# Users and visual features rounded as one matrix, w2's quarters rounded later, and the early softmax's sums and products on GpSimd

## The chip, the cores and the metric

The kernel runs on one core of a Trainium2 chip. The metric is the device time of one execution in microseconds (us); lower is better.

## The reference, cut to what matters

A recommender scores 2048 rows. Each row has a user id (one of 125,000 embeddings of 64 numbers), four small categorical fields, a scale and 256 visual features. A factorization machine (`fm`) and a network of three layers are added, and a softmax over two classes closes it:

```python
vis = visual @ visu_w.T + visu_b                      # 256 -> 64
x = concatenate([embeddings.reshape(B, 5 * 64), vis]) # user, hour, gender, attribute, age, visual
x = relu(x @ w1.T + b1)                               # 384 -> 512
x = relu(x @ w2.T + b2)                               # 512 -> 512
x = x @ w3.T + b3                                     # 512 -> 2
return softmax(fm + x, axis=1)
```

## The kernel before, in words

The rows are worked in 8 groups of 256, each of two tiles of 128 rows. Every product is made of three TensorE passes in a rounded type: a number is split into a high part (rounded on ScalarE, names ending in `_hi`) and the rest (subtracted on VectorE, `_lo`); hi by hi, hi by lo and lo by hi are added in PSUM. So every matrix that is computed in the kernel goes TensorE, ScalarE, VectorE, TensorE before it can be used again.

The four small fields need no matrix of inputs: their tables are multiplied by the first layer's weights once at the start (`fold`), and a row picks its sums by a 0/1 matrix (`hot_scaled`). What remains as a true input of layer 1 is one 128x256 matrix per group, `xa_hi` and `xa_lo`: 64 partitions of visual features (`project`, L701, six matmuls into `ps_xa`) and 64 partitions of user embeddings. The users come by an indirect DMA on GpSimd's queue (L285, one per tile, 128 rows of 64) into `user_rows`, with rows on partitions, and must be transposed. Before, ScalarE copies each group's users into the right half of a 128-wide zeroed buffer (`pad_copy`, L328, `user_pad`); TensorE transposes the two 128x128 squares (`transpose_users`, L714) into another bank or the other half of the bank (`user_bank`), where the users land on partitions 64 to 127; then ScalarE rounds the visual half (L339) and the user half (L347) apart, and VectorE takes the rest of each apart (L519, L525). For group 0 the order is written out by hand: the visual half of `xa` is rounded early, then the first layer's user and visual weights (`w1_raw`), then w2's quarters 0 to 3 (`w2_split`, L393, 128x512 each), with the padded copy of the users and the rounding of the user half between them, and both halves of the first hidden layer (`hidden_hi`, L377) before the last quarter. VectorE runs the same order a step later (L582 to L596).

From then on TensorE has a fixed order: for each group layer 2 of its first tile, table lookups for the factorization machine (`lookups`, L750), layer 1 of the next group, layer 2 of its second tile, and transpose and projection of the group after that (L863 to L870). Layer 2 leaves a tile's 128x512 hidden values in one of four PSUM banks (`ps_l2`); VectorE multiplies them by the two rows of w3 and sums (`output_dots`, L540, two instructions on 512 columns per tile).

At the end the first 14 tiles (`ALONE` = 14) have their softmax made together on VectorE and ScalarE (L651 to L660: add, maximum, subtract, exponent on ScalarE, sum, reciprocal, product), between the dots of tile 13 and those of tile 14. Then follow the dots of tile 14, its own two-class softmax (`alone_shift`, `alone_probs`), and the dots of tile 15, whose layer 2 is computed in two halves of 256 columns (L680 to L694). GpSimd at this point has only the sums and squares of the factorization machine (L308 to L316). SyncE waits for three signals on `probs_done` and writes the result out.

`keep_warm` (L807) are matmuls on zeros whose results are never used. `link` (L484) makes VectorE wait for its own instruction's semaphore before the next.

Of the kernel before, what the change touches and what calls it, by code (L numbers as in the profile page):

```python
# [4 lines left out]
P = 128  # L5
# [5 lines left out]
EMB = 64  # L11
# [23 lines left out]
def rec_program(nc, visual, user_ids, lookup_inputs, scale_cols, user_emb, fm_user, hidden1_w, fold_w,  # L35
# [10 lines left out]
    with ctx:  # L46
# [55 lines left out]
        user_pad = sb("user_pad", [P, 2, TILES_PER_GROUP, P])  # L102
# [66 lines left out]
        pad_zeroed = sem("pad_zeroed")  # L169
# [18 lines left out]
        pad_ready = sem("pad_ready")  # L188
# [8 lines left out]
        projected = sem("projected")  # L197
        transposed = sem("transposed")
# [17 lines left out]
        exp_done = sem("exp_done")  # L216
        alone_low = sem("alone_low")
# [11 lines left out]

        def vis_part(g):  # L230
            return ps_xa[0:EMB, 0:GROUP]

        def user_bank(g):

            return ps_fm[:, 0:GROUP] if g == 0 else ps_xa[:, GROUP:2 * GROUP]
# [46 lines left out]
        def _(pool):  # L282
# [8 lines left out]
            nc.gpsimd.memset(visw_hi[:, :, EMB:P], 0.0)  # L291
            nc.gpsimd.memset(visw_lo[:, :, EMB:P], 0.0).then_inc(visw_zeroed, 1)
            nc.gpsimd.memset(user_pad[:], 0.0).then_inc(pad_zeroed, 1)
# [23 lines left out]

        @block.scalar
        def _(act):
# [8 lines left out]
            def pad_copy(g, parity):  # L328
                act.wait_ge(user_in[g], 16 * TILES_PER_GROUP)
                nc.scalar.activation(user_pad[:, parity, :, EMB:P], user_rows[:, tiles(g), :],  # L330
                                     ACT.Copy).then_inc(pad_ready, 1)

# [4 lines left out]
            def vis_inputs_hi(g, parity):  # L337
                act.wait_ge(projected, g + 1)
                nc.scalar.activation(r(xa_hi[0:EMB, parity, :]), vis_part(g), ACT.Identity,  # L339
                                     bias=visb[0:EMB, 0:1]).then_inc(xa_hi_done, 1)  # L340

            def user_inputs_hi(g, parity):
                if g == 0:
                    act.wait_ge(transposed, 1)
                else:
                    act.wait_ge(projected, g + 1)
                nc.scalar.activation(r(xa_hi[EMB:P, parity, :]), user_bank(g)[EMB:P, :],  # L347
                                     ACT.Copy).then_inc(xa_hi_done, 1)
# [54 lines left out]
            nc.scalar.activation(r(visw_hi[:, :, 0:EMB]), visw, ACT.Copy).then_inc(visw_hi_done, 1)  # L403
# [18 lines left out]
            pad_copy(1, 1)  # L422
            round_scale(1, 1)
            user_inputs_hi(1, 1)
            vis_inputs_hi(1, 1)
# [10 lines left out]
            pad_copy(2, 0)  # L436
# [10 lines left out]
            for g in range(1, GROUPS - 2):  # L447
                parity = g % 2
                user_inputs_hi(g + 1, 1 - parity)
                vis_inputs_hi(g + 1, 1 - parity)  # L450
# [4 lines left out]
                pad_copy(g + 2, parity)  # L455
# [5 lines left out]
            user_inputs_hi(GROUPS - 1, 1)  # L461
            vis_inputs_hi(GROUPS - 1, 1)
# [18 lines left out]
        def _(dve):  # L481
# [35 lines left out]
            def vis_inputs_lo(g, parity, rounded):  # L517
                dve.wait_ge(xa_hi_done, rounded)
                nc.vector.scalar_tensor_tensor(out=r(xa_lo[0:EMB, parity, :]), in0=vis_part(g),  # L519
                                               scalar=visb[0:EMB, 0:1], in1=xa_hi[0:EMB, parity, :],  # L520
                                               op0=ALU.add, op1=ALU.subtract).then_inc(xa_lo_done, 1)
# [158 lines left out]
            for half in range(2):  # L680
# [12 lines left out]
                if not half:  # L693
                    alone_probs(0)  # L694
# [269 lines left out]
```

## Time and profile before

| | |
|---|---|
| three runs | 94.36, 94.8 and 95.14 us, median 94.8 |
| the profiled execution | 94.4 us |
| its span in the profile | 92.6 us |
| TensorE busy | 85.0 us (92%), 490 matmuls |
| VectorE busy | 67.7 us (73%) |
| ScalarE busy | 49.4 us (53%) |
| GpSimd busy | 39.1 us (42%) |
| TensorE's granted clock, mean | 0.994 |

The span runs from the first to the last instruction; the execution's own time is 1.8 us more. In a timeline the first number is the start in us from the span's start, the second the duration; with "x2" the second covers both from the first's start to the last's end. PE is TensorE, PEld its weight load, DVE VectorE, ACT ScalarE, POOL GpSimd. A matmul's end is modelled, so successive matmuls overlap in the rows and the distance between their starts is what one costs. Buffer numbers are left out of names: `w_hi` is `w1_hi` or `w2_hi`, `ps_l` one of the four banks of layer 2.

### The profile page before, as it was taken

How to read it: one execution, taken by the hardware profiler on the slowest of the kernel's cores; microseconds unless marked ns; L12 is line 12 of the kernel's file. 1: busy time of each engine (PE TensorE's matmuls, PEld its weight loads, DVE VectorE, ACT ScalarE, POOL GpSimd, SP SyncE). 2: the span in 40 equal slices, each digit the busy share in tenths (PEclk: the TensorE clock that was granted, in tenths of full speed). 3: DMA queues.
4: the chain of work that ended last, by engine and by line, in shares of the span. 5: the costliest groups of instructions: out<-in, count | busy, mean ns of one | idle time of the engine just before them, and what ended most of it. 6: DMA issues, size and time to landing. Idle time of an engine off the chain costs nothing.

```text
span 92.6 us, 1469 instructions
## 1 busy us (share of the span) xinstructions
PE 85.0 (92%) x490; PEld 70.4 (76%) x491; DVE 67.7 (73%) x185; ACT 49.4 (53%) x156; POOL 39.1 (42%) x44
## 2 busy tenths in 40 slices
PE   4989958999999999999999999999999999999900
PEld 1347636887998988898889888988898889888800
DVE  1449647999988998396739773977399985298971
ACT  5235497538589654674367436843684252940110
POOL 6475008778778777877778000000019520100000
PEclk9999999999999999999999999999999999999997
DMA  0999799999999999310100000000000000000000
GB/s 4 317 300 223 207 341 330 401 283 260 170 173 158 71 32 44 13 8 1 1 1 1 0 0 0 7 0 0 0 0 0 0 0 0 0 7 0 0 4 7
DMA packets 5289, 7.79 MB, mean 84 GB/s; under 512 B 1621, under 2 KB 2081, under 8 KB 5282
## 3 DMA queue, kind: packets, MB, share of 16 engines
q1 hardware_dynamic: 4258, 7.16, 22.7%
q0 software_dynamic: 1024, 0.54, 16.9%
q8 instruction: 4, 0.07, 0.3%
q14 instruction: 3, 0.02, 0.1%
HBM read 7.68 MB, written 0.02 MB: 83 GB/s over the span
## 4 chain that ended last, share of the span: by engine, by line
PE 68%; DVE 11%; DMA 7%; ACT 4%; SPq 4%; issue 3%; ACTq 0%; DVEq 0%
PE ps_l L772 12%; PE ps_l L775 12%; PE ps_l L774 12%; DMA w_raw<-w 7%; PE ps_xa L710 5%; PE ps_h L733 4%; DVE dot_sink L548 4%; PE ps_h L726 3%; PE ps_h L737 3%; PE ps_h L734 3%; PE ps_h L727 3%; DVE h_lo L530 2%; PE ps_fm L759 2%; PE ps_xa L718 2%; DVE dot_sink L688 2%
## 5 line engine op out<-in xcount | busy, mean ns | idle before, releaser
L548 DVE SCALAR_TENSOR_TENSOR dot_sink<-ps_l,out_b 128x512 f32<-128x512 f32 x24 | 15.6, 687 | 10.1 <-PE ps_l L775 10.1
L772 PE MATMUL ps_l<-w_hi,h_hi 128*128 128x512 f32 x56 | 22.2, 396 | 0.0
L775 PE MATMUL ps_l<-w_hi,h_lo 128*128 128x512 f32 x56 | 22.1, 395 | 0.0
L774 PE MATMUL ps_l<-w_lo,h_hi 128*128 128x512 f32 x56 | 22.1, 395 | 0.0
L285 POOL DMA_INDIRECT user_rows<-user_emb,emb_idx x16 | 17.1, 1069 | 11.0 <-DMA w_raw<-w 5.4
L300 POOL DMA_INDIRECT fm_rows<-fm_user,fm_idx x16 | 15.9, 992 | 4.9 <-issue 4.6
L775 PEld LDWEIGHTS ps_l<-w_hi,h_lo 128*128 128x128 f32 x56 | 10.5, 188 | 2.6
L774 PEld LDWEIGHTS ps_l<-w_lo,h_hi 128*128 128x128 f32 x56 | 10.5, 188 | 2.0
L772 PEld LDWEIGHTS ps_l<-w_hi,h_hi 128*128 128x128 f32 x56 | 10.5, 188 | 2.0
L530 DVE SCALAR_TENSOR_TENSOR h_lo<-ps_h,h_hi 128x512 fp32r<-128x512 f32 x16 | 10.4, 681 | 1.2 <-ACT h_hi L379 1.2
L347 ACT ACTIVATE xa_hi<-ps_xa 64x256 fp32r<-64x256 f32 x7 | 2.7, 381 | 15.6 <-PE ps_xa L710 15.5
L379 ACT ACTIVATE h_hi<-ps_h 128x512 fp32r<-128x512 f32 x16 | 9.3, 592 | 3.2 <-PE ps_h L737 3.1
L386 ACT ACTIVATE ps_l<-out_b 128x512 f32<-128x512 f32 x14 | 8.3, 592 | 4.3 <-DVE dot_sink L548 4.3
L308 POOL TENSOR_TENSOR fm_total<-fm_sum,user_rows 128x768 f32<-128x768 f32 x1 | 1.9, 1916 | 18.3 <-DVE fm_sum L537 18.3
L726 PE MATMUL ps_h<-hot_scaled,fold_hi 128*128 128x256 f32 x32 | 9.4, 297 | 0.0
L733 PE MATMUL ps_h<-xa_hi,w_hi 128*128 128x256 f32 x32 | 9.0, 284 | 0.1
L727 PE MATMUL ps_h<-hot_scaled,fold_lo 76*128 76x256 f32 x32 | 8.9, 282 | 0.0
L734 PE MATMUL ps_h<-xa_hi,w_lo 128*128 128x256 f32 x32 | 8.9, 280 | 0.0
L737 PE MATMUL ps_h<-xa_lo,w_hi 128*128 128x256 f32 x32 | 8.6, 280 | 0.0
L810 PE MATMUL ps_l<-warm 128*128 128x512 bf16 x21 | 7.5, 489 | 0.1
L733 PEld LDWEIGHTS ps_h<-xa_hi,w_hi 128*128 128x128 f32 x32 | 6.1, 190 | 0.6 <-issue 0.6
L514 DVE TENSOR_TENSOR vis_lo<-vis_in,vis_hi 128x512 fp32r<-128x512 f32 x8 | 5.5, 693 | 1.1 <-ACT vis_hi L335 1.1
(121 smaller groups left out, 172.2 us busy)
## 6 DMA issues: line engine op xcount, KB each, us to landing
vis_in<-visual SPq DMA_DIRECT2D x8, 256.0 KB, 9.3
lookup_in<-lookup_inputs SPq DMA_DIRECT2D x8, 256.0 KB, 9.6
w_raw<-w SPq DMA_DIRECT2D x4, 256.0 KB, 7.2
out_b<-out_rows SPq DMA_DIRECT2D x1, 768.0 KB, 8.6
fold_w_sb<-fold_w SPq DMA_DIRECT2D x1, 512.0 KB, 3.4
user_rows<-user_emb,emb_idx POOLq DMA_INDIRECT x16, 9.8
w_raw<-hidden_w SPq DMA_DIRECT2D x1, 256.0 KB, 5.4
fm_rows<-fm_user,fm_idx POOLq DMA_INDIRECT x16
```

The costliest lines, as they stand in the source:

```text
L285: nc.gpsimd.indirect_dma_start(out=user_rows[:, t, :], out_offset=None, in_=user_emb, in_offset=bass.IndirectOffsetOnAxis(ap=emb_idx[:, t: ...
L300: nc.gpsimd.indirect_dma_start(out=fm_rows[:, t, :], out_offset=None, in_=fm_user, in_offset=bass.IndirectOffsetOnAxis(ap=fm_idx[:, t:t + ...
L530: nc.vector.scalar_tensor_tensor(out=r(h_lo[:, parity, 2 * j:2 * j + 2, :]), in0=ps_h[j][:], scalar=0.0, in1=h_hi[:, parity, 2 * j:2 * j + ...
L548: last = nc.vector.scalar_tensor_tensor(out=dot_sink[:, tile % 4, j, :], in0=rows, scalar=0.0, in1=w3_b[:, j, :], op0=ALU.max, op1=ALU.mul ...
L726: nc.tensor.matmul(o, r(fold_hi[:, mc]), r(hot_scaled[:, parity, :]), start=start, stop=False)
L727: nc.tensor.matmul(o, r(fold_lo[0:ROWS_A, mc]), r(hot_scaled[0:ROWS_A, parity, :]), start=False, stop=False)
L733: nc.tensor.matmul(o, r(w1_hi[:, mc]), r(xa_hi[:, parity, :]), start=False, stop=False)
L734: nc.tensor.matmul(o, r(w1_lo[:, mc]), r(xa_hi[:, parity, :]), start=False, stop=False)
L737: last = nc.tensor.matmul(ps_h[m // 2][:, m % 2, :], r(w1_hi[:, m * P:(m + 1) * P]), r(xa_lo[:, parity, :]), start=False, stop=stop)
L772: nc.tensor.matmul(o, hi, r(w2_hi[:, k, :]), start=(k == 0 and tile < ADDED_TILES), stop=False, skip_group_check=True)
L774: nc.tensor.matmul(o, hi, r(w2_lo[:, k, :]), start=False, stop=False, skip_group_check=True)
L775: last = nc.tensor.matmul(o, r(h_lo[:, parity, k, tc]), r(w2_hi[:, k, :]), start=False, stop=(k == KT - 1), skip_group_check=True)
```

## The change

Three things are done together. First, `xa` is one matrix: users are transposed straight from `user_rows` (128 rows by 64) into partitions 0 to 63 of `ps_xa`, where the projection has just put zeros, the visual half moves to partitions 64 to 127 (the host swaps the rows of the weights), and one ScalarE instruction and one VectorE instruction round both halves; the padded buffer, its zeroing on GpSimd and its copies on ScalarE are gone, and the transposes follow the projection. Second, in group 0 the inputs are rounded before w2's first quarter, and the two halves of the hidden layer before the quarters 1 and 2. Third, four of the seven steps of the early softmax move from VectorE to GpSimd; maximum and reciprocal stay on VectorE at later places, and tile 14's last two instructions go behind tile 15's dots.

```diff
             nc.gpsimd.memset(fold_bias[:], 0.0).then_inc(bias_zeroed, 1)
-            nc.gpsimd.memset(user_pad[:], 0.0).then_inc(pad_zeroed, 1)
...
+            both = lambda x: x.rearrange("p (t a) -> p t a", a=1).to_broadcast([P, ALONE, 2])
+            pool.wait_ge(dots_done, ALONE)
+            pool.wait_ge(base_done, 1)
+            nc.gpsimd.tensor_tensor(out=logits[:], in0=mlp[:, 0:ALONE, :], in1=base[:, 0:ALONE, :],
+                                    op=ALU.add).then_inc(early_logits, 1)
+            pool.wait_ge(early_top, 1)
+            nc.gpsimd.tensor_tensor(out=shifted[:], in0=logits[:], in1=both(top[:]),
+                                    op=ALU.subtract).then_inc(logits_shifted, 1)
+            pool.wait_ge(exp_done, 1)
+            nc.gpsimd.tensor_tensor(out=denom[:, 0:ALONE], in0=expd[:, 0:ALONE, 0], in1=expd[:, 0:ALONE, 1],
+                                    op=ALU.add).then_inc(early_sums, 1)
+            pool.wait_ge(early_inv, 1)
+            nc.gpsimd.tensor_tensor(out=probs[:, 0:ALONE, :], in0=expd[:, 0:ALONE, :], in1=both(inv[:, 0:ALONE]),
+                                    op=ALU.mult).then_inc(probs_done, 1)
...
+            def inputs_hi(g, parity):
+                act.wait_ge(xa_ready, g + 1)
+                nc.scalar.activation(r(xa_hi[:, parity, :]), ps_xa[:, 0:GROUP], ACT.Identity,
+                                     bias=visb).then_inc(xa_hi_done, 1)
...
-            vis_inputs_hi(0, 0)
             act.wait_ge(w1_in, 16)
             nc.scalar.activation(r(w1_hi[:]), w1_raw[:], ACT.Copy).then_inc(w1_hi_done, 1)
+            inputs_hi(0, 0)
             w2_split(0)
-            act.wait_ge(pad_zeroed, 1)
-            pad_copy(0, 0)
+            hidden_hi(0, 0, 0)
             w2_split(1)
-            user_inputs_hi(0, 0)
+            hidden_hi(0, 0, 1)
             w2_split(2)
-            hidden_hi(0, 0, 0)
-            hidden_hi(0, 0, 1)
             w2_split(3)
...
+            def inputs_lo(g, parity):
+                dve.wait_ge(xa_hi_done, g + 1)
+                nc.vector.scalar_tensor_tensor(out=r(xa_lo[:, parity, :]), in0=ps_xa[:, 0:GROUP], scalar=visb,
+                                               in1=xa_hi[:, parity, :], op0=ALU.add,
+                                               op1=ALU.subtract).then_inc(xa_lo_done, 1)
...
             plain_hot(0, 0)
+            inputs_lo(0, 0)
             w2_rest(0)
-            user_inputs_lo(0, 0, 2)
+            hidden_lo(0, 0, 0)
             w2_rest(1)
-            hidden_lo(0, 0, 0)
             hidden_lo(0, 0, 1)
             w2_rest(2)
             w2_rest(3)
...
             output_dots(ALONE)
+            dve.wait_ge(early_logits, 1)
+            nc.vector.tensor_tensor(top[:], logits[:, :, 0], logits[:, :, 1], ALU.max).then_inc(early_top, 1)
             dve.wait_ge(dots_done, ALONE + 1)
             alone_shift(0, base[:, ALONE, :])
             for half in range(2):
                 hc = slice(half * HALF, (half + 1) * HALF)
-                dve.wait_ge(l2_ready, TILES - 1 + half + 1)
                 if half:
+                    dve.wait_ge(early_sums, 1)
+                    nc.vector.reciprocal(inv[:, 0:ALONE], denom[:, 0:ALONE]).then_inc(early_inv, 1)
                     dve.wait_ge(half_done, 1)
                     link(nc.vector.tensor_tensor(last_base[:], base[:, TILES - 1, :], half_dots[:], ALU.add))
+                dve.wait_ge(l2_ready, TILES - 1 + half + 1)
...
-                if not half:
-                    alone_probs(0)
             dve.wait_ge(half_done, 2)
             alone_shift(1, last_base[:])
+            alone_probs(0)
             alone_probs(1)
...
-            def transpose_users(g, parity):
+            def transpose_users(g):
-                pe.wait_ge(pad_ready, g + 1)
+                pe.wait_ge(user_in[g], 16 * TILES_PER_GROUP)
                 for t in range(TILES_PER_GROUP):
-                    last = nc.tensor.transpose(user_bank(g)[:, t * P:(t + 1) * P], user_pad[:, parity, t, :],
-                                               ident[:])
-                if g == 0:
-                    last.then_inc(transposed, 1)
+                    last = nc.tensor.matmul(ps_xa[0:EMB, t * P:(t + 1) * P],
+                                            user_rows[:, g * TILES_PER_GROUP + t, :], ident[:],
+                                            start=True, stop=True, is_transpose=True)
+                last.then_inc(xa_ready, 1)
...
-                transpose_users(g + 2, parity)
                 project(g + 2, parity)
+                transpose_users(g + 2)
```

The order of ScalarE's instructions in group 0, before (L339 is the visual half of the inputs, L410 layer 1's weights, L395 a quarter of w2, L330 the padded copy, L347 the user half, L379 a half of the hidden layer):

```order
L339 ACTIVATE xa_hi<-ps_xa,visw_in 64x256
L410 ACTIVATE w_hi<-w_raw 128x512
L395 ACTIVATE w_hi<-w_raw 128x512
L330 ACTIVATE user_pad<-user_rows 128x2x64
L395 ACTIVATE w_hi<-w_raw 128x512
L347 ACTIVATE xa_hi<-ps_fm 64x256
L395 ACTIVATE w_hi<-w_raw 128x512
L379 ACTIVATE h_hi<-ps_h 128x512 x2
L395 ACTIVATE w_hi<-w_raw 128x512
```

And now, at the same place of ScalarE's order (L403 is layer 1's weights, L341 the whole input, L389 a quarter of w2, L373 a half of the hidden layer):

```order
L403 ACTIVATE w_hi<-w_raw 128x512
L341 ACTIVATE xa_hi<-ps_xa,visw_in 128x256
L389 ACTIVATE w_hi<-w_raw 128x512
L373 ACTIVATE h_hi<-ps_h 128x512
L389 ACTIVATE w_hi<-w_raw 128x512
L373 ACTIVATE h_hi<-ps_h 128x512
L389 ACTIVATE w_hi<-w_raw 128x512 x2
```

The padded copy is gone, the inputs are rounded once and before any quarter of w2, and the hidden halves stand one and two quarters earlier.

VectorE's order from tile 13's dots to those of tile 15's second half, before:

```order
L548 SCALAR_TENSOR_TENSOR dot_sink,mlp<-ps_l_1,out_b 128x512 x2
L653 TENSOR_TENSOR logits<-mlp,base 128x28
L654 TENSOR_TENSOR top<-logits 128x14
L655 TENSOR_TENSOR shifted<-logits,top 128x28
L657 TENSOR_TENSOR denom<-expd 128x14
L658 RECIPROCAL inv<-denom 128x14
L659 TENSOR_TENSOR probs<-expd,inv 128x28
L548 SCALAR_TENSOR_TENSOR dot_sink,mlp<-ps_l_2,out_b 128x512 x2
...
L688 SCALAR_TENSOR_TENSOR dot_sink,half_dots<-ps_l_3,out_b 128x256 x2
L672 RECIPROCAL inv<-denom 128x1
L673 TENSOR_SCALAR probs<-expd,inv 128x2
L686 TENSOR_TENSOR last_base<-base,half_dots 128x2
```

And now (L528 is a tile's dots, L628 and L630 tile 14's shift, L656 the halves of tile 15):

```order
L528 SCALAR_TENSOR_TENSOR dot_sink,mlp<-ps_l_1,out_b 128x512 x2
L528 SCALAR_TENSOR_TENSOR dot_sink,mlp<-ps_l_2,out_b 128x512 x2
L643 TENSOR_TENSOR top<-logits 128x14
L628 SCALAR_TENSOR_TENSOR negated<-mlp,base 128x2
L630 TENSOR_TENSOR lowest<-negated 128x1
L656 SCALAR_TENSOR_TENSOR dot_sink,half_dots<-ps_l_3,out_b 128x256 x2
L650 RECIPROCAL inv<-denom 128x14
L653 TENSOR_TENSOR last_base<-base,half_dots 128x2
L656 SCALAR_TENSOR_TENSOR dot_sink,mlp<-ps_l_0,out_b 128x256 x2
```

Nothing stands between the dots of tiles 13 and 14 any more; one maximum stands behind tile 14's, one reciprocal between the halves of tile 15.

## Rows read from the trace of the kernel before

**Rows 1.** Page, busy time: us (share) xinstructions.

```profile
PE 85.0 (92%) x490; PEld 70.4 (76%) x491; DVE 67.7 (73%) x185; ACT 49.4 (53%) x156; POOL 39.1 (42%) x44
```

**Rows 2.** Timeline of ScalarE, group 0: start, us, line, operation [idle before <-releaser].

```profile
11.60 0.63 ACT L395 ACTIVATE w_hi<-w_raw 128x512 fp32r<-128x512 f32 x1 [1.40 <-DMA w_raw<-w]
12.13 0.29 ACT L330 ACTIVATE user_pad<-user_rows 128x128 f32<-128x128 f32 x1
...
13.02 0.38 ACT L347 ACTIVATE xa_hi<-ps_fm 64x256 fp32r<-64x256 f32 x1
...
14.52 1.30 ACT L379 ACTIVATE h_hi<-ps_h 128x512 fp32r<-128x512 f32 x2 [0.47 <-PE ps_h L737]
```

**Rows 3.** Timeline of TensorE, start to group 1.

```profile
5.90 1.27 PE L824 MATMUL ps_fm<-fold_w_sb,early 128*128 128x256 f32 x4 [0.26 <-DVE ps_l L575]
...
10.41 1.25 PE L810 MATMUL ps_l<-warm 128*128 128x512 bf16 x5
12.57 0.41 PE L718 MATMUL ps_fm<-ident,user_pad 128*128 128x128 f32 x2 [0.91 <-ACT user_pad L330]
...
13.54 0.35 PE L733 MATMUL ps_h<-xa_hi,w_hi 128*128 128x256 f32 x1
...
15.90 0.50 PE L786 MATMUL ps_l<-w_hi,h_hi 128*128 128x512 f32 x1 [0.26 <-DVE h_lo L530]
...
18.80 0.38 PE L718 MATMUL ps_xa<-ident,user_pad 128*128 128x128 f32 x2
...
22.57 0.33 PE L758 MATMUL ps_fm<-tab_hi,hot 76*128 76x132 f32 x1
```

**Rows 4.** Timeline of GpSimd: the second gather, and its arithmetic near the end.

```profile
4.79 0.94 POOL L285 DMA_INDIRECT user_rows<-user_emb,emb_idx  x1 [0.30 <-issue]
...
69.15 1.92 POOL L308 TENSOR_TENSOR fm_total<-fm_sum,user_rows 128x768 f32<-128x768 f32 x1 [18.27 <-DVE fm_sum L537]
...
80.53 0.46 POOL L315 TENSOR_TENSOR fm_total<-fm_sum,user_rows 128x128 f32<-128x128 f32 x1 [4.39 <-DVE fm_sum L537]
```

**Rows 5.** DMA issues in 4.77 to 4.9 us: last number, us to landing.

```profile
user_rows<-user_emb,emb_idx POOLq DMA_INDIRECT x1, 6.7
```

**Rows 6.** Timeline of VectorE, groups 0 and 1.

```profile
15.15 1.39 DVE L530 SCALAR_TENSOR_TENSOR h_lo<-ps_h,h_hi 128x512 fp32r<-128x512 f32 x2 [0.57 <-ACT h_hi L379]
16.46 1.28 DVE L561 TENSOR_TENSOR w_lo<-w_raw,w_hi 128x512 fp32r<-128x512 f32 x2
...
21.84 0.47 DVE L519 SCALAR_TENSOR_TENSOR xa_lo<-ps_xa,visw_in,xa_hi 64x256 fp32r<-64x256 f32 x1
22.24 0.28 DVE L605 TENSOR_TENSOR tab_lo<-tab,tab_hi 76x132 fp32r<-76x132 f32 x1
```

**Rows 7.** Chain that ended last, 70 us on: start, us, what.

```profile
72.45 0.22 PE ps_xa L718 x2
...
85.05 0.23 ACT expd L474
```

**Rows 8.** Timeline of VectorE, 69 us to the end.

```profile
69.29 1.94 DVE L498 TENSOR_SCALAR hot<-lookup_in,early 76x256 fp32r<-76x256 int32 x1
...
84.40 0.19 DVE L653 TENSOR_TENSOR logits<-mlp,base 128x28 f32<-128x28 f32 x1
...
85.90 0.68 DVE L548 SCALAR_TENSOR_TENSOR dot_sink<-ps_l,out_b 128x512 f32<-128x512 f32 x1
...
87.51 0.42 DVE L688 SCALAR_TENSOR_TENSOR dot_sink<-ps_l,out_b 128x256 f32<-128x256 f32 x1
...
88.71 0.42 DVE L688 SCALAR_TENSOR_TENSOR dot_sink<-ps_l,out_b 128x256 f32<-128x256 f32 x1
...
90.33 0.16 DVE L672 RECIPROCAL inv<-denom 128x1 f32<-128x1 f32 x1 [0.46 <-ACT expd L477]
```

**Rows 9.** Timeline of TensorE, the last matmuls of tiles 14 and 15.

```profile
84.67 0.39 PE L775 MATMUL ps_l<-w_hi,h_lo 128*128 128x512 f32 x1
...
87.52 0.28 PE L803 MATMUL ps_l<-w_hi,h_lo 128*128 128x256 f32 x1
```

More of the change, by code:

```diff
@@ L196, in rec_program @@
         vis_lo_done = sem("vis_lo_done")
-        projected = sem("projected")
-        transposed = sem("transposed")
+        xa_ready = sem("xa_ready")
         xa_hi_done = sem("xa_hi_done")
@@ L216, in rec_program @@
         exp_done = sem("exp_done")
+        early_logits = sem("early_logits")
+        early_top = sem("early_top")
+        early_sums = sem("early_sums")
+        early_inv = sem("early_inv")
         alone_low = sem("alone_low")
@@ L515, in visual_lo @@
                                         ALU.subtract).then_inc(vis_lo_done, 1)
[L517 to L521, printed above, removed]
-            def user_inputs_lo(g, parity, rounded):
-                dve.wait_ge(xa_hi_done, rounded)
-                nc.vector.tensor_tensor(r(xa_lo[EMB:P, parity, :]), user_bank(g)[EMB:P, :],
-                                        xa_hi[EMB:P, parity, :], ALU.subtract).then_inc(xa_lo_done, 1)
+            def inputs_lo(g, parity):
[3 more added lines that the diff above has]
+                                               op1=ALU.subtract).then_inc(xa_lo_done, 1)
             def hidden_lo(g, parity, j):
@@ L709, in project @@
                         pe.wait_ge(vis_lo_done, g + 1)
-                    last = nc.tensor.matmul(ps_xa[:, 0:GROUP], r(w[:, k, :]), r(x[:, parity, k, :]),
-                                            start=(n == 0), stop=(n == len(passes) - 1))
-                last.then_inc(projected, 1)
-            def transpose_users(g, parity):
-                pe.wait_ge(pad_ready, g + 1)
+                    nc.tensor.matmul(ps_xa[:, 0:GROUP], r(w[:, k, :]), r(x[:, parity, k, :]),
+                                     start=(n == 0), stop=(n == len(passes) - 1))
+            def transpose_users(g):
+                pe.wait_ge(user_in[g], 16 * TILES_PER_GROUP)
                 for t in range(TILES_PER_GROUP):
-                    last = nc.tensor.transpose(user_bank(g)[:, t * P:(t + 1) * P], user_pad[:, parity, t, :],
-                                               ident[:])
-                if g == 0:
-                    last.then_inc(transposed, 1)
+                    last = nc.tensor.matmul(ps_xa[0:EMB, t * P:(t + 1) * P],
+                                            user_rows[:, g * TILES_PER_GROUP + t, :], ident[:],
+                                            start=True, stop=True, is_transpose=True)
+                last.then_inc(xa_ready, 1)
             def layer1_tables(m, parity, start=True):
@@ L840, in _ @@
             pe.wait_ge(ident_in, 16)
-            transpose_users(0, 0)
+            transpose_users(0)
             keep_warm(2, ps_l2[0][:])
             pe.wait_ge(w1_lo_done, 1)
-            pe.wait_ge(xa_hi_done, 2)
+            pe.wait_ge(xa_hi_done, 1)
             for j in range(2):
@@ L853, in _ @@
             first_layer2()
-            transpose_users(1, 1)
             project(1, 1)
+            transpose_users(1)
             layer2(0, 0, 1)
@@ L859, in _ @@
             layer1(1, 1)
-            transpose_users(2, 0)
             project(2, 0)
+            transpose_users(2)
             for g in range(1, GROUPS - 2):
@@ L945 @@
         "fm_user": fm_rows,
-        "hidden1_w": np.concatenate([vis_w, user_w]),
+        "hidden1_w": np.concatenate([user_w, vis_w]),
         "fold_w": fold_w,
```

68 lines of the change are left out of this document (13 added, 55 removed).

## The prediction

> **What bounds the kernel now.** I read the busy times first, then the timelines of TensorE, ScalarE and VectorE over the first 23 us, then the same over the last 20, and the landing of the gathers. TensorE is busy 92% of the span [rows 1]. From 18.80 on, where group 1's transposes start, until its last matmul ends at 87.52 + 0.28 = 87.80 [rows 3, 9], I find it waiting nowhere for more than a tenth of a microsecond. So the kernel has three parts: a head of 18.8 us in which TensorE waits for the inputs to be rounded, a body of 69 us that is as long as its matmuls, and a tail of 4.8 us on VectorE behind the last matmul (92.6 - 87.80). A change to ScalarE or VectorE in the body is worth nothing; the same change in head or tail can be worth its whole length. I work in the clock of the trace of before and shift the body.
>
> **The head.** The five warm matmuls that TensorE has ahead of group 0's transposes are issued from 10.41, and their row ends at 11.66 [rows 3]. The transposes start only at 12.57, because ScalarE pads the users at 12.13, behind w2's quarter at 11.60, which had itself waited for its transfer [rows 2, 3]. The users were there earlier: the second gather was issued at 4.79 and took 6.7 to land, 11.49 [rows 4, 5]. Without the padded copy the transposes can start at about 11.75, 0.8 earlier; the warm matmuls and the gather end within 0.2 of each other, so both bound it. The user half was rounded 0.45 after the transposes (13.02) and took 0.38 for 64x256 [rows 2]; both halves in one pass of 128x256 lie between that 0.38 and the 0.63 of a 128x512 pass, and I take 0.5, near the smaller shape of the same input. It ends at 11.75 + 0.45 + 0.5 = 12.7 instead of 13.4. Layer 1 started at 13.54, 0.14 after its input [rows 3]; now at 12.84, 0.7 earlier.
>
> Not all of that reaches the end, because the work on w2 is moved behind. ScalarE's first hidden half starts 0.98 after layer 1 (14.52 - 13.54), now at 13.82. From there it has hidden half, quarter 1, hidden half, quarter 2, quarter 3 in a row. The two halves took 1.30 together, and quarter to padded copy was 0.53 (12.13 - 11.60) [rows 2], so I count 0.55 per pass: the second half starts at 14.9 and is done at 15.5, the last quarter at 16.6; in the old order the last quarter followed the halves that end at 15.82, so it was done near 16.4. VectorE follows: first rest of the hidden layer 0.63 after ScalarE's start as before (15.15 - 14.52 [rows 2, 6]), at 14.45; then a rest of w2, then the second hidden rest from 15.7 to 16.4, then two rests of w2 of 1.28 together, done near 17.6 against 17.74 [rows 6]. TensorE starts layer 2 at 15.90 - 0.70 = 15.20, runs four matmuls, waits some 0.3 for the second hidden rest, and is through the remaining eight at about 18.3; twelve matmuls took 2.9 before (15.90 to 18.80) [rows 3]. So the first layer 2 ends 0.5 earlier, not 0.7.
>
> The next gate is `tab_lo`, which VectorE finished at 22.24 + 0.28 = 22.52, just before TensorE's lookups at 22.57 [rows 3, 6]. VectorE's order to there starts 0.1 earlier (17.6 for 17.74) and loses one of the two 64-partition rests, whose distance to the next instruction was 0.40 (22.24 - 21.84) [rows 6]. So this gate opens 0.5 earlier too. **Head: -0.5.** The bounds are 0 (a gather that lands 0.8 later, or the last quarter of w2 that decides) and -0.8 (the transposes' own shift).
>
> **The body.** Transposes and projection change places. The pair of transposes takes 0.22 of TensorE per group [rows 7], with a weight load between them that the short matmuls don't hide. After the change the stationary matrix has 64 columns instead of 128, and the last load to show is that of layer 2 behind the second transpose. No load of 64 columns stands in the trace, so I bound it: 0 if the pair stays at 0.22, and half of it, 0.11, if load and matmul both shrink, over the seven groups that are transposed after group 0, 0 to -0.77. The load of layer 2 remains uncovered either way, so I take the nearer end, the row itself, and give it a small part: **-0.2.** A loss is possible only if the new form of the transpose is slower, which is a rival below. The padded copies and the second rounding (ScalarE, VectorE) lie beside matmuls and are worth nothing here.
>
> The trace shows 0.22 for two transposes with 128 columns of weights. The Trainium skill, "TensorE: Matmul & The Clock Gate", section "LDWEIGHTS (loading the stationary operand)", says that a weight load lasts as long as the matrix has columns, whatever its rows. No load of 64 columns is in the trace; by that rule the load halves and this term would be near -0.4 instead of -0.2.
>
> **The tail.** Tile 14 leaves TensorE at 84.67 + 0.39 = 85.06, but VectorE starts its dots at 85.90, because the early softmax holds it from 84.40 on [rows 8, 9]. With four of its seven steps on GpSimd, one on ScalarE as ever, and maximum and reciprocal put behind, the dots can start at 85.17, 0.73 earlier. From there to tile 15's first half were 1.61 (87.51 - 85.90) [rows 8]; the maximum adds about 0.1: 86.9, and TensorE is ready by then. From first to second half were 1.20 (88.71 - 87.51) [rows 8], in which tile 14's reciprocal and product (moved out) are replaced by one reciprocal; I take 0.15 off: 87.95. TensorE ends at 87.80, so with 0.1 for the signal it forbids anything before 87.9. VectorE and TensorE would meet there, 0.76 earlier than 88.71. Tile 14's two small instructions now fall into the 0.46 in which VectorE waits for the last exponent [rows 8].
>
> The hidden cost is GpSimd. Between the maximum (done near 86.65) and the reciprocal (wanted at 87.65) lie a subtraction on GpSimd, the exponent, and a sum on GpSimd. Its additions took 1.92 for 768 columns and 0.46 for 128 [rows 4], 2.3 ns per column and 0.17 for the start; 28 columns are an estimated 0.23, 14 columns 0.20. With the exponent at 0.23 [rows 7] and 0.08 per signal the chain takes 0.9 and fits. If a small operation costs no less than the 128-column one, 0.46, the chain takes 1.4 and the second half starts 0.4 later, at 88.3. Bounds -0.3 and -0.8; I take the linear estimate with a little for signals: **-0.7.**
>
> **Sum.** -0.5 - 0.2 - 0.7 = -1.4 us. The profiled execution took 94.4 (span 92.6 and 1.8 around it), so 93.0 by its own time. The median of the runs is 94.8, 0.4 more than this execution, and 1.4 off it is 93.4. I forecast 93.3; its own range is 92.4 to 94.0.
>
> **Rivals.** *GpSimd and VectorE get in each other's way.* While GpSimd's 1.92 us addition ran from 69.15, a VectorE instruction of 76x256 that started at 69.29 took 1.94 [rows 4, 8], until about where the addition ended. If an instruction of one engine is held so long by the other's, the subtraction on GpSimd is held until the dots of tile 15's first half are over (86.9 + 0.75 = 87.65), and subtraction, exponent, sum and signals follow: 88.5, reciprocal and `last_base` 88.9. Then the tail gains nothing or loses 0.2, and the time is 94.8 - 0.7 + 0.1 = 94.2. For it speaks the one row; against it, that the dots read PSUM and that the second addition, at 80.53, took only 0.46 beside VectorE's work. The Trainium skill, "SBUF — State Buffer", section "SBUF: two separate sides", states such a lock, held for the whole instruction, between GpSimd and a VectorE instruction with two SBUF inputs; the row agrees in kind. Chance 0.13.
>
> *The head gives nothing.* TensorE now waits for the gather itself. If it lands 0.7 later than 11.49, or w2's last quarter decides, only tail and body gain: 94.8 - 0.9 = 93.9. Against: the gate at 17.6 stands before the 18.1 at which TensorE wants that quarter. Chance 0.13.
>
> *The transposes become dearer.* TensorE has no slack in the body, so a cost there counts seven times. The matmuls of the fold on unrounded numbers cost 1.27/4, about 0.3 per record, and each needed two records (four for two) [rows 3], where a transpose has one record at 0.11. If the new call ran like an ordinary unrounded matmul, a 128-column transpose would cost about 0.3, 0.2 more, 14 times: +2.7, and 94.8 - 1.2 + 2.7 = 96.3, slower by 1.5%. From 0.2 per pair (1.2/7 = 0.17) on it eats the gain. Against: the call still asks for a transpose, with the same 128 moving columns. Chance 0.06.
>
> **How the numbers follow.** The main case has the remaining 0.68. About 1% is what three runs can tell here (they spread 0.8): faster means under 93.85, slower over 95.75. Faster are nearly all of the main case (0.64) and half of the second rival (0.06): 0.70. Slower is the third rival with a little for the unforeseen: 0.07. The rest, 0.23, is the same. The range goes from 92.4 (all bounds of the gains) to 94.5, which takes in the first two rivals and leaves the third out.
>
> **What would show it.** Right: group 0's transposes at 11.7 to 11.8 instead of 12.57; layer 1 at 12.8; the first matmul behind the first layer 2 near 18.3; lookups of group 0 near 22.05; tile 14's dots 0.1 after its last matmul; GpSimd's small operations at 0.2 to 0.3; VectorE's second half of tile 15 within 0.2 of the last matmul. Wrong: TensorE waiting for `h_lo`, `w_lo` or `tab_lo` at its old times; VectorE waiting for GpSimd before the 14-column reciprocal; more than 0.22 for a pair of transposes, or a longer way from one group's projection to the next.

## The result, and the profile after

Over 20 runs of each, the changed kernel takes 93.73 us in the median (93.18 to 96.47), the kernel before 94.99 (93.94 to 96.77). The ratio is 0.9904, with a 95% interval of 0.9878 to 0.993: faster by 1.0%, about 0.9 us. Here and in the table further down, medians are over all runs and ratios leave out those in a slower state of the chip, such as the 96.47, so that 0.9904 is not the quotient of the two medians (0.987). The profiled execution took 93.51 us with a span of 91.4 and a granted clock of 1.0; before it took 94.4 with a span of 92.6. So the span lost 1.2 us and the execution 0.9. That difference has a section below.

The page of the kernel after: busy times, and the shares of the chain that ended last.

```profile
PE 85.2 (93%) x490; PEld 70.7 (77%) x491; DVE 63.4 (69%) x173; ACT 45.1 (49%) x140; POOL 38.9 (43%) x47
...
PE 80%; DMA 10%; DVE 3%; ACT 2%; issue 1%; POOL 1%; ACTq 0%; DVEq 0%
```

Against [rows 1], VectorE lost 4.3 us and ScalarE 4.3, TensorE nothing. As TensorE bounds the body, nearly all of what was taken off the other two bought nothing there. The gain has to be looked for at both ends.

The head, TensorE's timeline of the kernel after (start, us, line, operation), the rows that answer to [rows 3]:

```profile
10.60 1.25 PE L776 MATMUL ps_l<-warm 128*128 128x512 bf16 x5
12.09 0.38 PE L684 MATMUL ps_xa<-ident,user_rows 128*64 128x128 f32 x2 [0.24 <-DMA user_rows<-user_emb,emb_idx]
...
13.13 0.36 PE L699 MATMUL ps_h<-xa_hi,w_hi 128*128 128x256 f32 x1 [0.22 <-ACT xa_hi L341]
...
15.46 0.50 PE L752 MATMUL ps_l<-w_hi,h_hi 128*128 128x512 f32 x1 [0.29 <-DVE h_lo L510]
...
16.27 0.39 PE L753 MATMUL ps_l<-w_hi,h_lo 128*128 128x512 f32 x1
16.66 0.50 PE L752 MATMUL ps_l<-w_hi,h_hi 128*128 128x512 f32 x1
...
18.63 0.40 PE L677 MATMUL ps_xa<-vis_hi,visw_hi 128*128 128x256 f32 x2
...
22.36 0.23 PE L724 MATMUL ps_fm<-tab_hi,hot 76*128 76x132 f32 x1
```

And ScalarE's, for [rows 2]:

```profile
12.51 0.47 ACT L341 ACTIVATE xa_hi<-ps_xa,visw_in 128x256 fp32r<-128x256 f32 x1 [1.68 <-PE ps_xa L684]
...
14.09 0.60 ACT L373 ACTIVATE h_hi<-ps_h 128x512 fp32r<-128x512 f32 x1 [0.58 <-PE ps_h L703]
14.58 0.62 ACT L389 ACTIVATE w_hi<-w_raw 128x512 fp32r<-128x512 f32 x1
15.10 0.59 ACT L373 ACTIVATE h_hi<-ps_h 128x512 fp32r<-128x512 f32 x1
```

The wait for the padded copy (0.91) is gone, and a wait of 0.24 for the gather stands in its place. Layer 1 starts 0.41 earlier than before, the first layer 2 0.44, but the matmul behind that only 0.17 (18.63 for 18.80) and the lookups 0.21 by their first matmul, 0.31 by their second. At 16.66 TensorE waits 0.16 for the second rest of the hidden layer, which the quarter of w2 at 14.58 has put back (two matmuls in a row are 0.23 apart elsewhere, here 0.39). The matmul behind it comes 0.34 later instead of 0.23, so the wait costs 0.27 in all. VectorE's row of that rest:

```profile
15.93 0.68 DVE L510 SCALAR_TENSOR_TENSOR h_lo<-ps_h,h_hi 128x512 fp32r<-128x512 f32 x1
```

The tail, VectorE's timeline of the kernel after, for [rows 8]:

```profile
84.72 0.69 DVE L528 SCALAR_TENSOR_TENSOR dot_sink<-ps_l,out_b 128x512 f32<-128x512 f32 x1 [0.72 <-PE ps_l L741]
...
85.94 0.17 DVE L643 TENSOR_TENSOR top<-logits 128x14 f32<-128x14 f32 x1
...
87.05 0.23 DVE L650 RECIPROCAL inv<-denom 128x14 f32<-128x14 f32 x1
87.21 0.12 DVE L653 TENSOR_TENSOR last_base<-base,half_dots 128x2 f32<-128x2 f32 x1
87.51 0.42 DVE L656 SCALAR_TENSOR_TENSOR dot_sink<-ps_l,out_b 128x256 f32<-128x256 f32 x1 [0.18 <-PE ps_l L769]
```

GpSimd's, the four moved steps:

```profile
84.08 0.24 POOL L313 TENSOR_TENSOR logits<-mlp,base 128x28 f32<-128x28 f32 x1 [3.46 <-DVE dot_sink L528]
86.19 0.24 POOL L316 TENSOR_TENSOR shifted<-logits,top 128x28 f32<-128x28 f32 x1 [1.87 <-DVE top L643]
86.76 0.21 POOL L319 TENSOR_TENSOR denom<-expd 128x14 f32<-128x14 f32 x1 [0.34 <-ACT expd L459]
87.36 0.24 POOL L322 TENSOR_TENSOR probs<-expd,inv 128x28 f32<-128x28 f32 x1 [0.39 <-DVE inv L650]
```

And TensorE's last matmul, for [rows 9]:

```profile
87.13 0.28 PE L769 MATMUL ps_l<-w_hi,h_lo 128*128 128x256 f32 x1
```

TensorE ends at 87.41, 0.39 earlier than before (87.80). VectorE's second half of tile 15 starts 0.10 after that; it was 0.91 [rows 8, 9]. VectorE now waits there for TensorE (0.18), the releaser that one wants to see. 0.39 and 0.81 are the 1.20 of the span.

### The profile page after: what moved, and what is told of

It is laid out like the page before. It is cut to its first block, busy times and chain, and to the rows that moved or that the text cites. A ratio compares the mean times of both kernels' runs of the same rounds, so it can differ in the third digit from the quotient of the medians.

```text
span 91.4 us, 1443 instructions
## 1 busy us (share of the span) xinstructions
PE 85.2 (93%) x490; PEld 70.7 (77%) x491; DVE 63.4 (69%) x173; ACT 45.1 (49%) x140; POOL 38.9 (43%) x47
## 4 chain that ended last, share of the span: by engine, by line
PE 80%; DMA 10%; DVE 3%; ACT 2%; issue 1%; POOL 1%; ACTq 0%; DVEq 0%
PE ps_l L738 14%; PE ps_l L741 14%; PE ps_l L740 14%; DMA user_rows<-user_emb,emb_idx 8%; PE ps_xa L677 5%; PE ps_h L699 4%; PE ps_h L692 4%; PE ps_h L703 4%; PE ps_h L700 4%; PE ps_h L693 4%; PE ps_xa L684 2%; PE ps_fm L725 2%; DMA ids<-user_ids 2%; PE ps_l L752 2%; PE ps_fm L724 2%
## 5 line engine op out<-in xcount | busy, mean ns | idle before, releaser
L528 DVE SCALAR_TENSOR_TENSOR dot_sink<-ps_l,out_b 128x512 f32<-128x512 f32 x24 | 15.6, 687 | 12.5 <-PE ps_l L741 12.5
L738 PE MATMUL ps_l<-w_hi,h_hi 128*128 128x512 f32 x56 | 22.7, 405 | 0.0
L341 ACT ACTIVATE xa_hi<-ps_xa,visw_in 128x256 fp32r<-128x256 f32 x8 | 3.8, 473 | 16.4 <-PE ps_xa L684 16.4
L373 ACT ACTIVATE h_hi<-ps_h 128x512 fp32r<-128x512 f32 x16 | 9.3, 592 | 3.2 <-PE ps_h L703 3.2
```

Of the source, the lines that this page charges most:

```text
L528: last = nc.vector.scalar_tensor_tensor(out=dot_sink[:, tile % 4, j, :], in0=rows, scalar=0.0, in1=w3_b[:, j, :], op0=ALU.max, op1=ALU.mul ...
L738: nc.tensor.matmul(o, hi, r(w2_hi[:, k, :]), start=(k == 0 and tile < ADDED_TILES), stop=False, skip_group_check=True)
```

## The experiments

Each kernel is the changed one with an edit, unless it says "before". Outside is the execution's time less its span, median of the kernel's runs. The runs were made in several series, each with the kernel before beside it; kernels of different series are compared by their ratios first.

| kernel | median us | ratio to before, 95% | outside us |
|---|---|---|---|
| before | 94.8 to 95.0 | | 1.79 |
| the change | 93.73 | 0.9904, 0.9878 to 0.993 | 2.17 |
| e1_tail_only | 94.09 | 0.9942, 0.9907 to 0.9977 | 1.87 |
| e2_head_only | 94.81 | 1.0012, 0.9971 to 1.0053 | 2.06 |
| e3_old_quarters | 94.00 | 0.9933, 0.989 to 0.9975 | 2.14 |
| e4_hidden_together | 93.46 | 0.9885, 0.9842 to 0.9929 | 2.13 |
| e5_hold_w2 | 94.41 | 0.9962, 0.9921 to 1.0003 | 2.16 |
| e6_triple_shift | 94.24 | 0.9947, 0.9908 to 0.9986 | 2.46 |
| e7_double_transposes | 95.51 | 1.005, 1.001 to 1.009 | 2.10 |
| e8_together_hold | 93.68 | 0.9891, 0.9833 to 0.9949 | 2.18 |
| e9_late_before | 97.28 | 1.0227, 1.0172 to 1.0283 | 1.80 |
| e10_late_after | 98.66 | 1.0426, 1.0358 to 1.0494 | 2.08 |
| e11_together_cooler | 93.50 | 0.9879, 0.9824 to 0.9934 | 2.21 |
| e12_fewer_warm | 93.53 | 0.9879, 0.9826 to 0.9933 | 2.18 |

**The tail alone, on the kernel before.**

```diff
+            nc.gpsimd.tensor_tensor(out=logits[:], in0=mlp[:, 0:ALONE, :], in1=base[:, 0:ALONE, :],
...
-            link(nc.vector.tensor_tensor(logits[:], mlp[:, 0:ALONE, :], base[:, 0:ALONE, :], ALU.add))
...
```

> The kernel before with the early softmax's sums and products on GpSimd and nothing else of the change. My theory: tail and head are independent, so tile 15's second half starts 0.1 after TensorE's last matmul instead of 0.9 after it, and the time falls by 0.8 us (ratio 0.9915). Rival: the tail is all of the change's measured gain (0.9 us, ratio 0.990) and the head is worth nothing in the median. Second rival: GpSimd's operations are held by VectorE's: gain under 0.2.

0.6% faster (0.2 to 0.9%), so the interval excludes no gain. In its profiled run the inputs of the lookups came 2 us late, so only the tail is read from it: the last matmul starts at 90.00, and the second half follows 0.11 after its end.

```profile
90.39 0.42 DVE L699 SCALAR_TENSOR_TENSOR dot_sink<-ps_l,out_b 128x256 f32<-128x256 f32 x1 [0.19 <-PE ps_l L813]
```

**The head and the body alone.** The changed kernel with the old softmax on VectorE.

```diff
-            nc.gpsimd.tensor_tensor(out=logits[:], in0=mlp[:, 0:ALONE, :], in1=base[:, 0:ALONE, :],
...
+            link(nc.vector.tensor_tensor(logits[:], mlp[:, 0:ALONE, :], base[:, 0:ALONE, :], ALU.add))
...
```

> The changed kernel with the early softmax back on VectorE as before: only the joined inputs and the new order of w2's quarters. My theory: TensorE's whole stream ends 0.3 to 0.4 earlier, and so does the kernel (ratio 0.996 to 0.997). Rival: nothing (ratio 1.000 within 0.002), since the gather sets the start of group 0's transposes and takes from run to run what the order gives.

In the profile TensorE's last matmul starts 0.52 earlier than in [rows 9]. The second half of tile 15 waits for nothing and starts 0.94 after TensorE's end, as before (VectorE's row and TensorE's last):

```profile
88.22 0.42 DVE L649 SCALAR_TENSOR_TENSOR dot_sink<-ps_l,out_b 128x256 f32<-128x256 f32 x1
```

```profile
87.00 0.28 PE L763 MATMUL ps_l<-w_hi,h_lo 128*128 128x256 f32 x1
```

Yet the time does not move: 1.0012. The interval allows a gain of 0.3 us, not the 0.7 of the prediction's head and body. The table's last column says where some of it goes: 0.27 more outside the span than before. But the spans don't fall either: over the runs that the ratio uses they are 92.7 in the median, and 92.6 for the kernel before in the same series. The profiled run, with its 92.1, is the fastest of the twelve, so the earlier TensorE in it is not what most of them had. By the ratios the two parts give 0.6% and nothing, and the whole 1.0%; the intervals allow that the parts add up and don't show it.

**The old order of w2's quarters.**

```diff
-            inputs_hi(0, 0)
             w2_split(0)
-            hidden_hi(0, 0, 0)
             w2_split(1)
-            hidden_hi(0, 0, 1)
+            inputs_hi(0, 0)
             w2_split(2)
+            hidden_hi(0, 0, 0)
+            hidden_hi(0, 0, 1)
             w2_split(3)
```

> The changed kernel, with group 0's inputs rounded behind w2's quarters 0 and 1 and both hidden halves behind quarter 2, as before. If the new order is what the head gives, layer 1 starts near 13.6 again and the time is 0.3 to 0.4 us above the changed kernel (ratio to before near 0.993). Rival: the order is worth nothing, because the last rest of w2 and the second hidden rest set the end of the first layer 2 in both: same time as the changed kernel within 0.1.

ScalarE's timeline shows the whole input behind two quarters, 0.37 later than in the changed kernel, though the transposes started 0.2 earlier:

```profile
11.60 1.37 ACT L389 ACTIVATE w_hi<-w_raw 128x512 fp32r<-128x512 f32 x2 [1.69 <-DMA w_raw<-w]
12.88 0.46 ACT L341 ACTIVATE xa_hi<-ps_xa,visw_in 128x256 fp32r<-128x256 f32 x1
```

Layer 1 starts at 13.48 instead of 13.13, but by the matmul behind the first layer 2 only 0.11 is left (18.74 and 18.63). So in this pair of profiles the new order of the quarters gains 0.35 in front and gives most of it back in the wait for the second hidden half, which costs 0.27. The ratio is 0.9933 for 0.9904, with intervals that overlap: what the order is worth in the time isn't shown.

**Both hidden halves ahead of w2's quarter 1.** ScalarE's edit is shown; VectorE's rests move likewise.

```diff
             hidden_hi(0, 0, 0)
-            w2_split(1)
             hidden_hi(0, 0, 1)
+            w2_split(1)
```

> The changed kernel, with both hidden halves of group 0 before w2's quarter 1 on ScalarE and VectorE. My theory: in the changed kernel TensorE waits some 0.3 us inside the first layer 2 for the second hidden rest (started 15.93). With the halves together that rest starts near 15.4, the first layer 2 then waits a little for w2's quarters instead and ends near 18.4 instead of 18.8: 0.2 to 0.4 us below the changed kernel. Rival: the last rest of w2 moves 0.4 later and takes it all back: no difference.

TensorE's timeline: the first layer 2 takes 3.04 to the matmul behind it (18.16 - 15.12), where the changed kernel takes 3.17 (18.63 - 15.46).

```profile
11.73 0.38 PE L684 MATMUL ps_xa<-ident,user_rows 128*64 128x128 f32 x2
...
15.12 0.50 PE L752 MATMUL ps_l<-w_hi,h_hi 128*128 128x512 f32 x1 [0.26 <-DVE h_lo L510]
...
18.16 0.40 PE L677 MATMUL ps_xa<-vis_hi,visw_hi 128*128 128x256 f32 x2
```

Here the gather landed before the warm matmuls ended, and the transposes start at 11.73, just where the prediction put them. The median is 0.27 below the change's, well inside the intervals: not shown to be better.

**w2 held back for the users' gather.** SyncE waits for group 0's users before it issues w2's quarter 1.

```diff
             w2_chunk(0)
+            sp.wait_ge(user_in[0], 16 * TILES_PER_GROUP)
             w2_chunk(1)
```

> The changed kernel, with SyncE's queue held before w2's quarter 1 until group 0's users have landed, so that the gather shares the DMA engines with less. If the landing of the second gather (6.7 to 7.5 us after its issue in the profiles so far) is what starts group 0's transposes, it lands 1 us or more earlier and the transposes start right behind the five warm matmuls; the three held quarters and all that follows in the queue land later, and the first layer 2 waits for w2 instead: 0.5 to 3 us longer in all. Rival: the landing doesn't depend on the rest of the traffic and stays at 6.7 to 7.5 us.

```profile
user_rows<-user_emb,emb_idx POOLq DMA_INDIRECT x1, 5.1
```

The DMA view gives 5.1 us from issue to landing, against 7.2 in the changed kernel and 6.7 in [rows 5]. So the gather is slowed by the transfers on the other queue. In the profile the transposes start at 11.72, right behind the warm matmuls, so landing still earlier could buy nothing. The ratio is no better than the change's, and the median is 0.7 above it. The intervals of the ratios overlap, and the profiled run's first layer 2 takes 3.16, as in the changed kernel, so a wait for the held quarters isn't shown. **The same with quarter 2, and with the hidden halves together**, gave 93.68 from four runs, no gain over e4:

```diff
             w2_chunk(1)
+            sp.wait_ge(user_in[0], 16 * TILES_PER_GROUP)
             w2_chunk(2)
```

> Both hidden halves of group 0 before w2's quarter 1 (as in the run with the halves together), and SyncE's queue held only before w2's quarter 2 until group 0's users have landed. If the gather bounds the head and two quarters are little enough to hold, the transposes follow the warm matmuls and the time falls below the run with the halves together by 0.1 to 0.3 us. Rival: what is held (out_b, the tables, group 1's inputs) is late for group 1 and the time rises by 0.5 us or more.

**GpSimd's subtraction three times.** Nothing reads the two additional results.

```diff
+            for n in range(2):
+                nc.gpsimd.tensor_tensor(out=spare[n][:], in0=logits[:], in1=both(top[:]), op=ALU.subtract)
```

> The changed kernel, with the early softmax's subtraction on GpSimd done three times (the first two into spare tiles). Each took 0.24 us, so the exponent comes 0.4 to 0.5 later. In the changed kernel the sum on GpSimd is done at 86.97 and VectorE's reciprocal starts at 87.05, and tile 15's second half starts 0.1 after TensorE's last matmul. My theory: GpSimd's chain has only 0.1 of slack, so the end comes 0.2 to 0.4 later (ratio to the changed kernel 1.002 to 1.004). Rival: there is more slack than the rows show (the second half waits for TensorE anyway): no difference.

GpSimd's timeline, and VectorE's behind it:

```profile
85.91 0.44 POOL L318 TENSOR_TENSOR spare<-logits,top 128x28 f32<-128x28 f32 x2 [1.86 <-DVE top L646]
86.31 0.24 POOL L319 TENSOR_TENSOR shifted<-logits,top 128x28 f32<-128x28 f32 x1
```

```profile
87.13 0.24 DVE L653 RECIPROCAL inv<-denom 128x14 f32<-128x14 f32 x1 [0.28 <-POOL denom L322]
...
87.42 0.43 DVE L659 SCALAR_TENSOR_TENSOR dot_sink<-ps_l,out_b 128x256 f32<-128x256 f32 x1
```

0.40 more on GpSimd makes the reciprocal wait (0.28 <-POOL), and the second half starts 0.29 after TensorE's end (86.85 + 0.28 = 87.13) instead of 0.10. So the path through GpSimd has a slack of some 0.2. The median rose by 0.5 (0.4 by the ratios, whose intervals overlap); 0.19 can be this wait, and 0.29 stands outside the span.

**The transposes of groups 1 to 7 made twice.**

```diff
-                for t in range(TILES_PER_GROUP):
+                for t in list(range(TILES_PER_GROUP)) * (2 if g else 1):
```

> The changed kernel, with each pair of transposes of groups 1 to 7 issued twice. My theory: TensorE has no slack in the body and a pair costs 0.22 whether its weights have 64 or 128 columns, so the time rises by 7 x 0.2 = 1.4 us (1.5%). If a load of 64 columns were what a transpose costs, half of that: 0.7 to 0.8 us. Rival: the body has slack and nothing is seen.

The chain of waits shows four transposes at 0.44, 0.11 each:

```profile
36.45 0.44 PE ps_xa L684 x4
```

Seven times 0.22 is 1.54; the time rose by 1.4 by the ratios and by 1.78 by the medians. In the body a transpose costs about what its row says.

**The first lookup input late, in the kernel before (e9) and after (e10).** Its transfer is issued behind w2's quarter 0.

```diff
-            group_in(0)
+            sp.dma_start(vis_in[:, 0], visual[:, 0]).then_inc(visual_in[0], 16)
...
             w2_chunk(0)
+            sp.dma_start(lookup_in[:, 0], lookup_inputs[:, 0]).then_inc(lookups_in[0], 16)
```

> The kernel before, with the lookup input of group 0 issued behind w1, the identity and w2's quarter 0 on SyncE's queue, so that it lands some 1 to 3 us later. In a profile taken in between, this input came 2 us late by itself and TensorE waited for it before the table matmuls of group 0. My theory: the five warm matmuls and the transposes stand behind these, so TensorE's table matmuls start 1 to 2 us later than at 9.3 and the kernel is 0.5 to 2 us slower than before. It is the partner of the next run.

> The changed kernel with the same late lookup input. My theory of why the head's gain is missing in the median: when the table matmuls of group 0 are late, the transposes stand behind them in both kernels, and what the new order gives is gone. Then this run lies 0.8 us (the tail alone) below its partner with the late input, and its first matmul of tile 1 starts at the same distance from the table matmuls as the partner's, within 0.15. Rival: the head's 0.3 to 0.4 us stay, and the difference to the partner is 1.1 to 1.3 us.

The expected advantage of the changed kernel did not come: it is slower than its partner, by 1.4 us in the median and by 2.0% in the ratios. The chain of waits of e9:

```profile
12.29 0.36 PE ps_h L727
...
13.49 1.94 PE ps_l L811 x5
15.43 0.43 PE ps_fm L719 x2
...
23.05 0.23 PE ps_l L773
```

and that of e10:

```profile
12.43 0.55 PE ps_h L693
...
14.47 2.16 PE ps_l L777 x5
16.63 0.43 PE ps_xa L685 x2
...
24.60 0.23 PE ps_l L739
```

Step by step: the tables start 0.14 later, the tables' matmuls take 0.84 more (14.47 - 12.43 for 13.49 - 12.29), the five warm matmuls 0.22 more, and from the transposes to tile 1 0.35, of which 0.27 is the wait for the second hidden half, with the slower matmul behind it. The 1.06 in the middle is TensorE's clock, in the windows of e9 and of e10:

```profile
12.00:13.00 1.00, 0.71 (x6) 0.74 (x7) 1.00 (x4) 0.98 (x4) 0.00 (x0) 1.00 1.45 258
...
14.00:15.00 1.00, 1.00 (x4) 0.45 (x3) 0.32 (x1) 0.00 (x0) 0.21 (x1) 0.50 0.83 310
```

```profile
12.00:13.00 1.00, 0.57 (x3) 0.60 (x4) 1.00 (x3) 0.00 (x0) 0.00 (x0) 0.50 1.39 273
...
17.00:18.00 1.00, 1.00 (x4) 0.32 (x3) 0.40 (x1) 0.90 (x2) 0.69 (x2) 0.50 0.96 377
```

(the first number behind the five engines is the granted clock; 0.50 is the 1.2 GHz level.) In both TensorE stood idle for 2.1 to 2.4 us before the tables. In e10 the clock was down when it resumed, in e9 it fell a microsecond later. Why it fell earlier in e10 isn't settled: its visual inputs also came later, so TensorE had been emptier. That the new order of w2 causes the loss is not shown; what the rows give it is the 0.27. And the two kernels' runs differ in clock, as the two profiles do. At a mean granted clock of 0.96 to 0.965, e9 took 99.82 and 100.11, and e10 98.4 to 99.25 in five runs; near 0.98, e9 took 97.0 and 97.57, and e10 97.76; above 0.99 there are only runs of e9, 96.5 and 96.58 (its ratio rests on the last four). At the low clock, then, the changed kernel took 1.1 less on average, near 0.98 no less, and its median is the higher because it came to the low clock in five runs of six, e9 in two. With so few runs this is an indication and not a proof.

**Two warm matmuls instead of five ahead of the transposes,** with the hidden halves together (e11) and in the change itself (e12).

```diff
-            keep_warm(5, ps_l2[0][:])
+            keep_warm(2, ps_l2[0][:])
```

> Both hidden halves of group 0 before w2's quarter 1, and two warm matmuls instead of five ahead of group 0's transposes. If TensorE's own queue (late table matmuls, then 1.2 us of warm matmuls) holds the transposes in the runs whose inputs come late, the median falls 0.1 to 0.4 us below the run with the halves together (93.46, ratio 0.9885). Rival: the gather lands at 11.5 to 12.0 and sets the transposes anyway: same time within 0.1; or the idle TensorE loses clock: slower by 0.5 us or more.

> The changed kernel with two warm matmuls instead of five ahead of group 0's transposes, nothing else. Same question without the other edit: 0.1 to 0.3 us below the changed kernel (ratio to before 0.987 to 0.989) if TensorE's queue holds the transposes, the changed kernel's 0.990 if the gather does.

Transposes at 11.52 in e11 (11.73 in e4) and at 11.74 in e12 (12.09 after; its gather took 6.6), although their table matmuls start later than after's 9.49, at 9.88 and 10.26. The medians, 93.50 and 93.53, are the change's within the intervals. As e4, they beat the kernel before; that they beat the change isn't shown.

## Why the prediction was right, and where it was off

The forecast was 93.3 us, and 93.73 is 0.4 above it, inside the range. The direction and the tail were right; the median is under the 93.85 that the prediction drew for "faster", and the ratio of 0.9904 just short of that line's 1%. In the pair of profiles the head and the body gave 0.39 of their 0.7, and the time shows none of it (e2). That the total came so near is luck in part: the tail gave 0.1 more than forecast, and the time outside the span, which the sum held fixed, rose by 0.4.

**The tail held.** -0.7 was forecast and -0.81 measured, and by the working given: tile 14's dots right behind its last matmul (84.72, after 84.28 + 0.40), VectorE and TensorE meeting at the end of the last matmul, GpSimd's operations at 0.24 for 28 columns and 0.21 for 14, where the linear estimate from [rows 4] gave 0.23 and 0.20. e1 shows the term by itself in the time: 0.6%, 0.55 us, with an interval (0.2 to 0.9) that holds the 0.8. It can't become larger without a shorter TensorE, as VectorE now waits for that.

**The lock between GpSimd and VectorE did not bite.** The subtraction at 86.19 took 0.24 though VectorE ran small steps and then dots from 86.37 on; e6 had two more beside them at 0.44 for both. The held VectorE instruction of [rows 8] is in the trace of the kernel after again (1.93 from 68.9 on, 0.34 to 0.53 elsewhere), but no GpSimd instruction is held by these dots. The Trainium skill, "SBUF — State Buffer", section "SBUF: two separate sides", states its lock for a VectorE instruction in a two-port mode or with two SBUF inputs. The dots take one of their two inputs from PSUM, as the prediction had said against the rival, and the trace agrees.

**The head was mis-sized.** -0.5 was forecast. In the pair of profiles it is -0.31 where tile 2's layer 2 starts in the chains of waits, at 26.28 for 26.59 before:

```profile
26.59 0.23 PE ps_l L772
```

The step that failed in this pair is the landing of the gather, taken over from before at 11.49. The chain of waits of the kernel after has it at 11.96:

```profile
4.75 7.21 DMA user_rows<-user_emb,emb_idx
...
26.06 0.22 PE ps_xa L684 x2
26.28 0.23 PE ps_l L738
```

Each forecast start is then late by about 0.3: 12.09 for 11.75, 13.13 for 12.84, 15.46 for 15.20, 18.63 for 18.3, 22.36 for 22.05. So the steps between were right, the 0.3 wait and all (0.27 measured); the input of the sum was a transfer that takes 6.5 to 7.8 us from profile to profile, and 5.1 with w2 held back. e4, where it landed in time, has transposes at 11.73 and lookups at 21.88.

The gather is not the only input, though. In the profiles of e3 to e8 it has landed in time, and the transposes come 1.09 after the start of the five warm matmuls. There TensorE's own queue sets their start: the table matmuls ahead of it begin at 9.59 to 10.97, and at 9.26 in the profile of before, the earliest of all. The latest two, in e7 and e8, go back to the first lookup input, which took 5.1 and 5.6 us to land, and 3.7 in the profile of before. From e8's chain of waits, and from its timeline of TensorE:

```profile
3.35 5.56 DMA lookup_in<-lookup_inputs
```

```profile
10.97 0.35 PE L693 MATMUL ps_h<-hot_scaled,fold_hi 128*128 128x256 f32 x1 [1.59 <-DVE fold_lo L537]
...
13.09 0.38 PE L685 MATMUL ps_xa<-ident,user_rows 128*64 128x128 f32 x2
```

Before, the wait of 0.91 for the padded copy could hide tables that started up to 0.9 later; in the changed kernel only a late gather hides them. The prediction had the warm matmuls and the gather both bound the transposes, but took the times of both from one trace, and among its rivals only the gather comes late. How often the tables set the head in runs without a profile isn't shown; e2's interval (a gain of 0.3 at most) does not exclude the rival in which the head gives nothing.

**The body gave almost nothing.** -0.2 was forecast, -0.08 measured (-0.39 at the end, -0.31 at tile 2). The pair of transposes still takes 0.22, as [rows 7]. What changed is the weight load, by its tile's rows (minimum, median and maximum in ns), before and after:

```profile
L718 PEld LDWEIGHTS ps_xa<-ident,user_pad x14: 138/139/142, 18.6 to 72.3; 128*128 128x128 f32 x14
```

```profile
L684 PEld LDWEIGHTS ps_xa<-ident,user_rows x16: 108/110/111, 12.1 to 72.6; 128*64 128x64 f32 x16
```

The load fell from 139 to 110 ns, and the transposes did not follow. The Trainium skill, "TensorE: Matmul & The Clock Gate", section "LDWEIGHTS (loading the stationary operand)", has the load go by the columns, which would be half; the measurement decides, a fifth less and no time gained. The row itself was the better forecast, and the small part added to it was wrong. The rival of dearer transposes fell with the same row.

**What the sum left out.** The prediction took span plus 1.8 us. That 1.8 is not fixed: it is 1.75 to 1.89 in 57 runs of the kernel before and 2.05 to 2.24 in 19 of the kernel after, medians 1.79 and 2.17. The spans of these runs fell from 92.9 in the median (92.6 to 93.1 in the three series that they come from) to 91.6, by some 1.3 us, near the 1.4 that were forecast; 0.4 came back where no row of the profile lies. By the table most of it goes with the head (e2 2.06, e1 1.87; e9 and e10, without and with it, 1.80 and 2.08), and two more GpSimd instructions added 0.29 (e6). First and last rows of the spans are alike, so the rows don't tell what it is; that stays open.

## What to carry to other kernels

Read an end of a kernel and its body by different rules: here a softmax of 1.5 us on the last engine (84.40 to 85.90 in [rows 8]), moved off it, was worth 0.8 of them, while most of the 4 us taken off each of two engines that are not the bound was worth nothing. Where an edit takes away a wait, name every transfer that can be waited for next, those too that the old wait had hidden, and give their landings as ranges over several runs, not as the numbers of one. Compare execution times beside spans: a change of a few tenths can lie wholly outside the span.

## What was not expected

- The time outside the span moves with the program, by 0.4 to 0.7 us (1.79 before, 2.17 after, 2.46 with two more small GpSimd instructions).
- An indirect gather of 128 rows of 64 numbers landed after 5.1 us with w2's quarters 1 to 3 held back, after 6.0 with 2 and 3 held, and after 6.5 to 7.8 us in the twelve other profiles.
- A late input in the head can cost more than itself: after TensorE had stood idle for it, it was granted 0.50 of its clock for several microseconds in e9 and e10. e10's tables started 2.9 us later than the change's (12.43 for 9.49) and its median is 4.9 us longer; e9's started 3.0 later than before's (12.29 for 9.26) and it lost only 2.5.
